# One opening block for the delta rule, and attention's weights and first batch prepared during the expert layer

### Which function is being tuned?

```python
x = x + _L0_attn_a_ref(_layernorm(x), W_qkvz, W_ba, conv_weight, A_log, dt_bias, norm_weight, W_out)
x = x + _L0_ffn_ref(_layernorm(x), ...)      # experts
x = x + _L0_attn_b_ref(_layernorm(x), wq, bq, wk, bk, wv, bv, wo, bo)
x = x + _L0_ffn_ref(_layernorm(x), ...)      # the same weights

# in _L0_attn_a_ref, the part that the opening makes
ba = (hidden_states @ W_ba).reshape(Bb, Ss, NUM_K, 2 * RATIO)
b, a = ba[..., :RATIO], ba[..., RATIO:]
g = -jnp.exp(A_log) * jax.nn.softplus(a + dt_bias)
beta = jax.nn.sigmoid(b)
# then a scan over tokens: state = state * exp(g); delta = (v - k state) * beta; state += k delta; out = q state

# in _L0_attn_b_ref
q, k, v = x @ wq.T + bq, x @ wk.T + bk, x @ wv.T + bv          # 16 heads of 16
scores = jnp.where(causal, jnp.einsum('bhqd,bhkd->bhqk', q, k) * scale, -jnp.inf)
out = jnp.einsum('bhqk,bhkd->bhqd', jax.nn.softmax(scores, -1), v)
return out.transpose(0, 2, 1, 3).reshape(Bx, Tx, C) @ wo.T + bo
```

### What was edited?

The loads, the norm and the factors become one block, `opening`. x is loaded in four parts, one a batch, and each batch's statistics, norm, transposes and projection follow its own load. The projection of `W_ba` takes the weights as the stationary operand (64 columns) and 512 tokens as the moving one; its result is copied out and turned back by transposes. The first head's weights for the delta rule are loaded, split and scaled in this block. In the chain of the factors the reciprocal no longer stands behind the logarithm.

The first expert layer takes an object `Ahead`. From the fifth unit of the last group on, it loads attention's weights into the staging buffers of the expert weights, and one step of their split is put into each of five units, on ScalarE and on GpSimd; the four tiles of batch 0 are measured, normalized and turned between later units, into the same xh and xl. Attention's block then starts with its first projection, and zeroes its own buffers beside it. Its replication of the softmax sums by a matmul against the identity becomes a transpose. An input that no instruction read is dropped.

```diff
+        w_loaded, wo_loaded, nw_loaded = (core.sem(top, "d_" + n) for n in ("w_loaded", "wo_loaded", "nw_loaded"))
+
+        early = {n: Mark(core.sem(top, "d_" + n), per) for n, per in dict(w_hi=2, w_lo=2, wo_ready=1, nw_ready=1).items()}
+
+        def first_loads(sp):
+            sp.dma_start(wr[:, :, :], w_in[0, :, :, :]).then_inc(w_loaded, 16)
+            sp.dma_start(nwt[:, :], nw_in).then_inc(nw_loaded, 16)
+            sp.dma_start(wor[:, :, :], wout_in[0, :, :, :]).then_inc(wo_loaded, 16)
+
+        part = lambda half: slice(4 * P, WCOLS) if half else slice(0, 4 * P)
+
+        def first_hi(act, half):
+            act.wait_ge(w_loaded, 16)
+            nc.scalar.activation(wh[:, :, part(half)], wr[:, :, part(half)], ACT.Copy).then_inc(early["w_hi"].handle, 1)
+
+        def first_lo(pool, half):
+            early["w_hi"].wait(pool, 0, half + 1)
+            nc.gpsimd.tensor_tensor(wl[:, :, part(half)], wr[:, :, part(half)], wh[:, :, part(half)].bitcast(F32), ALU.subtract
+                                    ).then_inc(early["w_lo"].handle, 1)
+
+        def first_wo(act):
+            act.wait_ge(nw_loaded, 16)
+            nc.scalar.activation(nwt[:, :], nwt[:, :], ACT.Copy, scale=0.5 * float(D) ** 0.5
+                                 ).then_inc(early["nw_ready"].handle, 1)
+            early["nw_ready"].wait(act, 0)
+            act.wait_ge(wo_loaded, 16)
+            nc.scalar.activation(wo[:, 0, :, :], wor[:, :, :], ACT.Copy, scale=nwt[:, 0:1]).then_inc(early["wo_ready"].handle, 1)
+
...
+                def load_x(b):
+                    sp.dma_start(x[:, CHUNKS * b:CHUNKS * (b + 1), :], x_in.rearrange("(t p) c -> p t c", p=P)[
+                        :, CHUNKS * b:CHUNKS * (b + 1), :]).then_inc(ld_x[b], 16)
+
+                load_x(0)
+                sp.dma_start(core.cf[:, :, :], cf_in).then_inc(ld_cf, 16)
+                load_x(1)
+                sp.dma_start(wb[:, :, :], wba_in).then_inc(ld_w, 16)
+                sp.dma_start(rows[:, :, :], rows_in).then_inc(ld_w, 16)
+                load_x(2)
+                load_x(3)
+                sp.dma_start(tab[:, :, 6 * FACT:TABW], taps_in).then_inc(ld_taps, 16)
+                sp.dma_start(core.ch[:, :, :], ch_in).then_inc(ld_ch, 16)
+                first_loads(sp)
...
+                nc.gpsimd.memset(core.consts[:, :], -0.5).then_inc(made, 1)
+                pool.wait_ge(made, 1)
+                for b in range(BATCH):
+                    own = slice(CHUNKS * b, CHUNKS * (b + 1))
+                    pool.wait_ge(s_mean, CHUNKS * (b + 1))
+                    nc.gpsimd.tensor_scalar(rstd[:, own], mv[:, own, 1], LN_EPS, None, ALU.add).then_inc(s_eps, 1)
+                    pool.wait_ge(s_eps, b + 1)
+                    nc.gpsimd.tensor_tensor(rstd[:, own], rstd[:, own], core.consts[:, 0:CHUNKS], ALU.pow).then_inc(s_rstd, 1)
+                pool.wait_ge(ld_cf, 16)
+                nc.gpsimd.tensor_copy(core.ident_b, core.ident).then_inc(made, 1)
+                first_lo(pool, 0)
+                first_lo(pool, 1)
...
+                def turn(g):
+                    pe.wait_ge(s_norm, 2 * (g + 1))
+                    if g >= 2:
+                        pe.wait_ge(s_lo, g - 1)
+                    for j in range(2):
+                        for k in range(KT):
+                            m = nc.tensor.transpose(bank[g % 2][:, (j * KT + k) * P:(j * KT + k + 1) * P],
+                                                    xn[:, g % 2, j, k * P:(k + 1) * P], core.ident)
+                    m.then_inc(s_turn, 1)
+
+                def project(b):
+                    tok = slice(b * SEQ, (b + 1) * SEQ)
+                    pe.wait_ge(s_lo, 2 * (b + 1))
+                    if b >= 2:
+                        pe.wait_ge(s_out, b - 1)
+                    three_pass(nc, bank[2 + b % 2][0:2 * NUM_V, :],
+                               [(wbh[:, k, :], wbl[:, k, :], xh[:, k, tok], xl[:, k, tok]) for k in range(KT)]).then_inc(s_mm, 1)
+
+                def back(b):
+                    pe.wait_ge(s_out, b + 1)
+                    for c in range(CHUNKS):
+                        at = c * 2 * NUM_V
+                        m = nc.tensor.transpose(bank[4 + b][:, at:at + 2 * NUM_V], bat[:, b, c * P:(c + 1) * P],
+                                                core.ident[0:2 * NUM_V, 0:2 * NUM_V])
+                    m.then_inc(s_back, 1)
+
+                pe.wait_ge(ld_cf, 16)
+                pe.wait_ge(w_lo, 1)
+                for b in range(BATCH):
+                    turn(2 * b)
+                    turn(2 * b + 1)
+                    if b:
+                        back(b - 1)
+                    project(b)
+                back(BATCH - 1)
...
+                def bring(b):
+                    act.wait_ge(s_mm, b + 1)
+                    nc.scalar.activation(bat[:, b, :], bank[2 + b % 2][0:2 * NUM_V, :], ACT.Copy).then_inc(s_out, 1)
+
+                act.wait_ge(ld_w, 32)
+                nc.scalar.activation(wbh[:, :, :], wb[:, :, :], ACT.Copy).then_inc(w_hi, 1)
                 nc.scalar.activation(ea[:, :], rows[:, 0, :], ACT.Exp).then_inc(s_ea, 1)
+                for b in range(BATCH):
+                    high(2 * b)
+                    high(2 * b + 1)
+                    if b == 2:
+                        first_hi(act, 0)
+                    bring(b)
+                first_hi(act, 1)
...
+                def measure(b):
+                    dve.wait_ge(ld_x[b], 16)
+                    for i in tiles_of(b):
+                        nc.vector.bn_stats(stats[:, i, :], x[:, i, :]).then_inc(s_stats, 1)
+                    for i in tiles_of(b):
+                        dve.wait_ge(s_stats, i + 1)
+                        nc.vector.bn_aggr(mv[:, i, :], stats[:, i, :]).then_inc(s_mean, 1)
+
+                def normalize(g):
+                    dve.wait_ge(s_rstd, g // 2 + 1)
+                    if g >= 2:
+                        dve.wait_ge(s_turn, g - 1)
+                    for j in range(2):
+                        i = 2 * g + j
+                        nc.vector.tensor_scalar(xn[:, g % 2, j, :], x[:, i, :], mv[:, i, 0:1], rstd[:, i:i + 1],
+                                                ALU.subtract, ALU.mult).then_inc(s_norm, 1)
+
+                def low(g):
+                    dve.wait_ge(s_hi, g + 1)
+                    nc.vector.tensor_tensor(pair_cols(xl, g), turned4(g), pair_cols(xh, g).bitcast(F32), ALU.subtract
+                                            ).then_inc(s_lo, 1)
+
+                def spread(b):
+                    dve.wait_ge(s_back, b + 1)
+                    nc.vector.tensor_copy(ba[:, 0, :, :, b, :], turned_back(b, 0)).then_inc(s_beta, 1)
+                    nc.vector.tensor_copy(ba[:, 1, :, :, b, :], turned_back(b, 1)).then_inc(s_alpha, 1)
+
+                measure(0)
+                dve.wait_ge(w_hi, 1)
                 nc.vector.tensor_tensor(wbl[:, :, :], wb[:, :, :], wbh[:, :, :].bitcast(F32),
-                                        ALU.subtract).then_inc(s_wl, 1)
-                for i in range(TILES):
-                    b, c = divmod(i, CHUNKS)
-                    dve.wait_ge(s_mm, 8 * (i // 8 + 1))
-                    nc.vector.tensor_copy(ba[:, :, :, c, b, :], bank[i // 8][:, (i % 8) * 64:(i % 8) * 64 + 64]
-                                          .rearrange("p (a k v) -> p a k v", a=2, v=RATIO)).then_inc(s_ev, 1)
-                dve.wait_ge(s_ev, TILES)
-                y, relu, neg, w, ln, tanh = (a[:, :, :] for a in t)
-                dve.wait_ge(s_ld, 48)
+                                        ALU.subtract).then_inc(w_lo, 1)
+                measure(1)
+                normalize(0)
+                normalize(1)
+                for b in range(1, BATCH):
+                    if b + 1 < BATCH:
+                        measure(b + 1)
+                    low(2 * b - 2)
+                    normalize(2 * b)
+                    low(2 * b - 1)
+                    normalize(2 * b + 1)
+                    if b >= 2:
+                        spread(b - 2)
+                low(pairs - 2)
+                low(pairs - 1)
+                spread(BATCH - 2)
+                spread(BATCH - 1)
+                dve.wait_ge(s_alpha, BATCH)
...
+                link(nc.vector.tensor_scalar(less, w, -1.0, None, ALU.add))
+                link(nc.vector.tensor_scalar(y, less, 0.0, None, ALU.is_equal))
+                link(nc.vector.tensor_tensor(less, less, y, ALU.add))
+                link(nc.vector.reciprocal(less, less))
+                link(nc.vector.tensor_tensor(less, less, neg, ALU.mult))
                 dve.wait_ge(s_a, 2)
-
-                link(nc.vector.tensor_scalar(w, w, -1.0, None, ALU.add))
-                link(nc.vector.tensor_scalar(y, w, 0.0, None, ALU.is_equal))
                 link(nc.vector.tensor_tensor(ln, ln, y, ALU.add))
-                link(nc.vector.tensor_tensor(w, w, y, ALU.add))
-                link(nc.vector.reciprocal(w, w))
```

(216 more changed lines are left out.)

140 lines of the change are left out of this document (68 added, 72 removed).

### Where does the old version spend its time?

How to read it: one execution, slowest core, us unless ns; L and a number is a source line. 1 busy time by engine, 2 the same in 40 slices (tenths; PEclk the granted TensorE clock), 3 DMA queues, 4 the chain that set the end, 5 groups by cost and what they waited for, 6 DMA issues and landing times. The chain is left out here.

```text
span 4183.4 us, 114465 instructions
## 1 busy us (share of the span) xinstructions
PE 3860.4 (92%) x44534; PEld 3092.5 (74%) x44534; DVE 2969.0 (71%) x5291; ACT 1910.8 (46%) x4558; POOL 2224.9 (53%) x2594
## 2 busy tenths in 40 slices
PE   4899999999999999999999997999997999799998
PEld 3677777777777777777777775888885554688887
DVE  3688888888888888888888885666554443665565
ACT  1455555555555555555555553323222333333232
POOL 0566666666666666666666664444432221244442
PEclk9899999999999999999999998999998998899999
DMA  1000000000000000000000001322220000232321
GB/s 48 2 12 12 3 12 12 2 12 12 3 12 12 2 12 13 3 12 12 12 3 12 2 3 35 100 92 79 94 62 28 1 1 1 74 101 84 88 78 61
DMA packets 61299, 127.60 MB, mean 31 GB/s; under 512 B 12376, under 2 KB 17368, under 8 KB 58592
## 3 DMA queue, kind: packets, MB, share of 16 engines
q1 hardware_dynamic: 60768, 120.29, 9.2%
HBM read 117.09 MB, written 3.16 MB: 29 GB/s over the span
## 5 line engine op out<-in xcount | busy, mean ns | idle before, releaser
L1529 POOL TENSOR_TENSOR f_il<-f_a,f_ih 128x512 fp32r<-128x512 f32 x264 | 342.6, 1298 | 642.8 <-ACT f_ih L1450 642.8
L835 DVE SCALAR_TENSOR_TENSOR a_bank<-d_raw,d_tabk,a_bank 128x512 f32<-128x512 f32 x768 | 570.5, 743 | 39.1 <-ACT a_bank L738 20.4
L1488 ACT ACTIVATE f_th<-f_bank 128x512 f32<-128x512 f32 x264 | 157.8, 598 | 740.5 <-PE f_bank L228 740.5
L1571 DVE SCALAR_TENSOR_TENSOR f_a<-f_th,f_bank 128x512 f32<-128x512 f32 x264 | 181.6, 688 | 375.2 <-ACT f_th L1488 375.2
L228 PE MATMUL f_bank<-f_xh,f_guh 128*128 128x512 f32 x1024 | 407.6, 398 | 0.0
L228 PE MATMUL f_bank<-f_xl,f_guh 128*128 128x512 f32 x1024 | 404.9, 395 | 0.0
L228 PE MATMUL f_bank<-f_xh,f_gul 128*128 128x512 f32 x1024 | 404.4, 395 | 0.0
L730 ACT ACTIVATE d_raw<-a_bank 128x512 f32<-128x512 f32 x256 | 153.4, 599 | 416.4 <-PE a_bank L228 416.4
L1410 PE MATMUL f_bank<-f_dph,f_il 128*128 128x256 f32 x1024 | 289.5, 283 | 0.0
L1410 PE MATMUL f_bank<-f_dph,f_ih 128*128 128x256 f32 x1024 | 287.8, 281 | 1.7 <-POOL f_il L1529 1.7
L1410 PE MATMUL f_bank<-f_dpl,f_ih 128*128 128x256 f32 x1024 | 289.3, 282 | 0.0
(11 more groups left out here) (306 smaller groups left out, 11497.7 us busy)
## 6 DMA issues: line engine op xcount, KB each, us to landing
f_wb<-f_held SPq DMA_DIRECT2D x512, 128.0 KB, 3.0
f_gur<-in_gu SPq DMA_DIRECT2D x16, 1024.0 KB, 6.2
a_wr<-in_w SPq DMA_DIRECT2D x16, 768.0 KB, 4.3
f_dpr<-in_dp SPq DMA_DIRECT2D x16, 512.0 KB, 7.6
a_wor<-in_wout SPq DMA_DIRECT2D x16, 256.0 KB, 4.6
x<-in_x SPq DMA_DIRECT2D x1, 2048.0 KB, 8.3
f_wb<-f_held SPq DMA_DIRECT2D x8, 256.0 KB, 3.6
out_x<-x SPq DMA_DIRECT2D x1, 2048.0 KB, 7.5
```

The source lines that it names most:

```text
L835: m = nc.vector.scalar_tensor_tensor(y, raw[:, blk, :, j - 1:j - 1 + P], tap(s.par, blk, j - 1), y, ALU.mult, ALU.add)
L1488: nc.scalar.activation(th[:, u.n % 2, :], bank[u.n % 2][:, :], ACT.Tanh, scale=0.5).then_inc(M["th"].handle, 1)
L1529: nc.gpsimd.tensor_tensor(il[:, u.n % IRING, :], a3[:, u.n % 2, :], ih[:, u.n % IRING, :].bitcast(F32), ALU.subtract).then_inc(M["il"].han ...
L1571: nc.vector.scalar_tensor_tensor(a1[:, two, :], th[:, two, :], 1.0, bank[two][:, :], ALU.add, ALU.mult).then_inc(M["a1"].handle, 1)
```

### How long did it take before?

| what | value |
|---|---|
| time, median of 3 runs | 4185.49 us (4184.86 to 4187.77) |
| profiled execution, its own time | 4185.21 us |
| its span in the trace | 4183.4 us |
| TensorE busy (PE) | 3860.4 us, 92% |
| VectorE busy (DVE) | 2969.0 us, 71% |
| ScalarE busy (ACT) | 1910.8 us, 46% |
| GpSimd busy (POOL) | 2224.9 us, 53% |
| granted TensorE clock, mean | 0.977 |

### What did the forecast say?

TensorE idling at two hand-overs between blocks was taken as the bound, time saved there moving everything behind it. Opening 40, attention 16.5 + 4, inserted work -2: 58.5 us less, so 4127 us, range 4116 to 4140.

### Faster or slower?

The edit saved 1.5% of the run time.

The changed kernel takes 4122.07 us (median of 4 runs, 4118.74 to 4127.01) against 4185.17 us for the kernel before (median of 4 runs, 4180.01 to 4187.77): 63.1 us less, a ratio of 0.9852 with a 95% interval of 0.9835 to 0.9869. The profiled execution took 4120.83 us.

The account below looks back on a forecast made before the run.

Parts of the forecast that it names:

- The opening: Start to the delta rule's first matmul: loads by batch and interleaved projection end the factors' copies near 32, saving about 40 us.
- The chain of the factors: Opening, behind the last copy of the projected factors: keeps its length, less perhaps 1.5 us.
- The tail: Before the delta rule's first matmul: of TensorE's 8.94 us idle some 8 go.
- The early split of the first weights: Delta rule's start: the split is done before TensorE needs it, so some 8 of 8.94 us go.
- The wide projection against the overlap: Opening: four runs of wide matmuls interleaved with the vector work; copies end near 32 instead of 62.5, 30 us together.
- The hand-over to attention: Expert layer's last matmul to attention's first projection: only last addition and barrier stay, about 2.5 us; 16.5 us go.
- Two us for the work inserted into the expert layer: First expert layer: splits and normalization fall into other engines' idle time; two TensorE turns and small delays cost about 2 us.
- Transposes for the replication: Attention: replication passes halve, 17.6 us of matmul against 10.2 of transposes; these overlap, so 4 us counted.
- The clock as the way to end slower: Long stages: granted mean falls from 0.977 to 0.96, 68 us more, about 4195 us; slower given 0.02.

### Why was the prediction right, and which of its steps missed?

The prediction was 4127 us, in a range of 4116 to 4140; measured were 4122.07 us against 4185.17. The main cause of the 63.1 us is what was forecast: TensorE stood idle at two hand-overs between blocks, and the change removes 35.7 us before the delta rule's first matmul (89.59 to 53.88) and 16.6 us before attention's first projection (a gap of 18.93 becomes 2.35). With the old opening put back alone the kernel took 4162.68 us, with the old hand-over put back alone 4143.62 us; the two losses, 40.6 and 21.6 us, add to 62.2. That this comes so near to 63.1 is partly chance: the profiled execution of each of the two has 2.9 us at the end of the delta rule, which neither edit touches, and both keep attention's transposes.

- **The opening, forecast 40 us: too large by 4.** The prediction let VectorE's work run without a break, so that the last low half would end by 27 us and the projected factors be copied by 32. They were copied at 35.09. The last low half ended at 31.76, because VectorE waited in the middle, as its timeline after the change shows:

```profile
18.59 0.69 DVE L363 TENSOR_TENSOR a_xl<-a_bank,a_xh 128x512 fp32r<-128x512 f32 x1 [1.83 <-ACT a_xh L304]
...
24.70 0.69 DVE L363 TENSOR_TENSOR a_xl<-a_bank,a_xh 128x512 fp32r<-128x512 f32 x1 [3.14 <-ACT a_xh L304]
```

  The row names ScalarE, but ScalarE itself waited for the turn (the transposes of the next tiles), and the turn stood in TensorE's queue behind the projection of the batch before, whose six matmuls followed each other every 0.43 us there:

```profile
14.57 0.69 PE L128 MATMUL a_bank<-a_xh,f_wbh 128*64 128x512 f32 x1 [2.03 <-DVE a_xl L363]
...
16.76 0.63 PE L128 MATMUL a_bank<-a_xh,f_wbl 128*64 128x512 f32 x1
17.19 1.17 PE L266 MATMUL a_bank<-cf,f_xn 128*128 128x128 f32 x8
```

  ScalarE's own order holds the next high half back in the same way: it copies the projection of the batch before out first, at 17.43, after 4.25 us of waiting for TensorE. A smaller part is GpSimd's split of the first weights, which this block now holds: beside it one pair of VectorE's normalizations took 2.62 us where others took 0.73, and with the splits out of this block the last copy ended at 34.46. The rest of the miss is small. The chain of the factors, from the last copy to the high half of the factors, got 0.8 us shorter where up to 1.5 were counted: its first addition took 1.33 us beside GpSimd's split, and 0.69 in the run without the splits in this block. The tail, from that high half to the delta rule's first matmul, lost 7.5 us where 8 were counted.
- **The early split of the first weights, counted as 8 us inside those 40: right.** It is that tail. With only the load and the split of the first head's weights put back into the delta rule's block, the wait for the split was 8.96 us again and the tail took 13.50 us instead of 5.99. Not counted was what follows it. After the long wait the first products took 0.63 us each, after the short one 0.39, and the first head's stretch is 1.9 us shorter in the changed kernel than in before.
- **The wide projection against the overlap: not separated in the prediction.** The projected factors were copied 27.4 us earlier, at 35.09 instead of 62.48. With the old form by tiles of 128 tokens, interleaved like the new one, they were copied at 46.80. The earlier loads (the statistics start 7.0 us earlier) and the overlap thus make 15.7 us of the 27.4, the form 11.7. The 11.7 hold some of the clock: the tile form ran at one slow pace throughout, while the wide matmuls of the last batch followed each other every 0.23 us instead of 0.43. A small matmul of the tile form followed the one before it every 0.21 us although only 64 columns moved, and the weight load beside it took 0.33. The Trainium skill says in "TensorE: Matmul & The Clock Gate", section "LDWEIGHTS (loading the stationary operand)", that this load's time goes by the number of columns loaded. The traces agree in that fewer columns load faster, but half the columns took two thirds of the time and not half: 0.33 us for 128 columns and 0.22 for 64 where the pace was slow, 0.19 and 0.13 where it was fast.

```profile
24.12 0.33 PEld L128 LDWEIGHTS a_bank<-f_wbh,a_xh 128*128 128x128 f32 x1
24.33 0.33 PEld L128 LDWEIGHTS a_bank<-f_wbl,a_xh 128*128 128x128 f32 x1
```

- **The hand-over to attention, forecast 16.5 us: right.** TensorE's gap before attention's first projection was to shrink to about 2.5 us, with only the last addition and the barrier left. It went from 18.93 to 2.35, by 16.6; with the old hand-over put back alone it was 18.88 again.
- **Two us for the work inserted into the expert layer (attention's splits, the norm of its first batch and two turns): too large, 0.9 can be seen.** GpSimd makes one low half in each unit of this layer. In the last units they start 4.22 us apart, and 4.65 and 4.67 where one of the two turns stands on TensorE:

```profile
3112.01 1.30 POOL L1687 TENSOR_TENSOR f_il<-f_a,f_ih 128x512 fp32r<-128x512 f32 x1 [2.81 <-ACT f_ih L1604]
3116.66 1.29 POOL L1687 TENSOR_TENSOR f_il<-f_a,f_ih 128x512 fp32r<-128x512 f32 x1 [3.36 <-ACT f_ih L1604]
3120.88 1.29 POOL L1687 TENSOR_TENSOR f_il<-f_a,f_ih 128x512 fp32r<-128x512 f32 x1 [2.92 <-ACT f_ih L1604]
3125.55 1.30 POOL L1687 TENSOR_TENSOR f_il<-f_a,f_ih 128x512 fp32r<-128x512 f32 x1 [3.38 <-ACT f_ih L1604]
```

  The splits and the norm cost nothing that lasts: behind a split alone GpSimd still idled 1.22 us before its low half, behind a split and a part of the norm 0.24, and the one low half that came late, by 0.1 us, was on time again a unit later. The last 21 units took 87.87 us in the four traces with the inserted work (the changed kernel and the three that keep this part of it) and 87.25 in the two without it (before, and the old hand-over put back). Yet the whole layer, from its first load to its last matmul, took 593.3 to 595.1 us with the inserted work and 597.0 and 597.2 without. Most of that difference lies ahead of the first inserted step: the ninety units before the last 21 took 379.80 us in those four traces and 381.00 in the two, 13 ns a unit, and 381.00 in all six in the second expert layer, into which nothing was inserted. Where these 13 ns come from stays open.
- **Transposes for the replication, forecast 4 us: right.** The 17.6 us of matmul on which the forecast rested were those of 15 of the 16 units, against 10.2 us of transposes in 16; the 4 us were a judgement below that difference. Copies of the same tile out of PSUM, matched between before and the changed kernel, show the distance between the two traces growing from 57.90 us in attention's 2nd unit to 61.81 in its 16th, 0.28 a unit. From the 4th unit to the 16th it grew by 3.4 to 3.6 us in all five traces with transposes; the matmul was not put back alone. One replication in before and one after, from the timelines:

```profile
3300.01 1.11 PE L1819 MATMUL b_mbank<-cf,b_rw 128*128 128x128 f32 x8
3301.05 0.37 PE L1845 MATMUL b_sbank<-b_k,b_q 32*128 32x128 f32 x1
```

```profile
3241.23 0.61 PE L1964 MATMUL b_mbank<-cf,b_rw 128*128 128x128 f32 x4
3241.97 0.34 PE L1989 MATMUL b_sbank<-b_k,b_q 32*128 32x128 f32 x1
```

  The matmul against the identity is eight instructions and holds TensorE for 1.04 us, the transpose is four and holds it for 0.74.
- **The clock as the way to end slower: it did not come.** It was to fall because TensorE would rest less. The granted mean is 0.979 against 0.977, and at the start of the delta rule it was the kernel with the long wait that had the lower clock (0.50 from 90 to 92.5 us in before, 1.00 from 54 to 56 in the changed kernel). Some of the gain of the profiled execution is the clock's, though, in stretches whose instructions the change leaves alone. The end of the delta rule is the clearest; there the same eight matmuls came twice, in before

```profile
2563.15 3.78 PE L720 MATMUL a_bank<-a_wo,d_rn 128*128 128x256 f32 x8 [0.69 <-ACT d_rn L819]
...
2570.71 3.78 PE L720 MATMUL a_bank<-a_wo,d_rn 128*128 128x256 f32 x8 [0.69 <-ACT d_rn L819]
```

  and in the changed kernel

```profile
2525.07 1.99 PE L779 MATMUL a_bank<-a_wo,d_rn 128*128 128x256 f32 x8 [0.69 <-ACT d_rn L878]
...
2530.38 3.78 PE L779 MATMUL a_bank<-a_wo,d_rn 128*128 128x256 f32 x8 [0.69 <-ACT d_rn L878]
```

  The windows of these stretches (length, busy time of PE, PEld, DVE, ACT and POOL, granted clock, DMA) give 0.50 for before and 1.00 for the changed kernel, that is the levels of 1.2 and 2.4 GHz:

```profile
2563.00:2567.00 4.00, 3.78 (x8) 2.52 (x8) 0.04 (x1) 0.09 (x1) 1.32 (x2) 0.50 0.00 0
```

```profile
2525.00:2528.00 3.00, 1.99 (x8) 1.44 (x8) 0.90 (x2) 0.01 (x1) 1.70 (x2) 1.00 0.02 5
```

  All four kernels with one thing put back had 3.78 twice, as before had, though each keeps most of the change. So these 2.9 us are not the work of a stage that the change rewrote; whether other executions of the changed kernel have them is not shown, as it has one trace. The 1.8 us in the second expert layer are the clock's too. From its first load to the store it took 599.91 us in before and 597.9 to 598.3 in the other five traces, and the difference lies in its first 21 units (126.4 us against 124.4 to 124.9); behind them all six agree within 0.1 us. In its first 40 us the granted clock was 0.70 in before and 0.79 in the other five. Why before alone had less there stays open, as it has one trace.

That the forecast of 58.5 us came so near is partly luck. The opening was counted 4.3 us too large. Made up for it were the clock in these two stretches (2.9 and 1.8 us), the expert layer, which got 1.9 us shorter where 2 us more were counted, and the first head (1.9), which was not counted.

### What carries over to other kernels?

Where TensorE bounds a kernel of several layers, look first at the gaps between its last matmul of one layer and its first of the next. Loads, splits and the first batch's norm fit into the last units of the layer before where the other engines idle in each unit; here only the two turns on TensorE showed a price, 0.9 us. In an interleaved start, mind the order in each engine's queue: here a projection stood ahead of the next batch's turn on TensorE, and VectorE waited 1.8 and 3.1 us for it with wide matmuls, 3.8 to 5.9 with small ones. So make such a projection wide and short. Turning the order round was not tried; with the wide form ScalarE's queue would have to be turned round too. When a run with one part put back differs by more than that part's stretch, compare the stretches that the edit does not touch before giving the difference a cause.

### What did the runs show that was not expected?

The same instructions at the same place of the program ran at either clock level from one execution to another: eight matmuls of 256 columns took 1.99 us in one trace (granted clock 1.00) and 3.78 in five (0.50 in before), and the stretch around them was 2.9 us shorter in that one. And a hand-over's price is more than its gap. After 8.94 us without work the delta rule's first products took 0.63 us each (granted clock 0.50), after 1.25 us 0.39 (1.00), and the first head's stretch was 166.7 to 166.8 us in the three traces with the long wait and 165.0 to 165.5 in the three with the short one.
